# Channel attention with depthwise convolution: another order on TensorE, Gram products of two heads, norms by squares

## What was changed

The order on TensorE becomes 1x1, band of tile 4, projection, taps of tile 3, and then transposes and Gram of the block before. The projection moves to banks 2, 3 and 4, the taps of tile 3 to banks 0 and 1. VectorE runs all three tiles in rounds of one tap each and adds the residual behind round 5 of 8; in an image's last block the norms stand before the last two rounds. The channels of q and k are laid out by pairs of heads, so that one product of k (96) with q (96) covers two heads, and the Gram matrix no longer holds the norms. These come from ScalarE: a Square of each finished tile with a sum, whose reciprocals eight small products (`norm_select`) bring to the partitions where they are needed.

```diff
         def y_banks(s, alone):
-            return (4 * s, 4 * s + 2) if alone else (0, 2)
+            return (4 * s, 4 * s + 2) if alone else (2, T4O)
...
+                def squares(j, s):
+                    blk = 2 * j + s
+                    blk = blk if isinstance(blk, int) else act.snap(blk)
+                    act.wait_ge(dw_chain, (b * NBLK + j * 2 + (s + 1)) * (ND * 8))
+                    for t in range(ND):
+                        act.wait_ge(sq_done, (b * NBLK + j * 2 + s) * ND + t)
+                        nc.scalar.activation(sqj[:, :], acc[:, s, t, :], ACT.Square, accum_out=ssq[:, t, at(blk, 1)]).then_inc(sq_done, 1)
...
                 with hinted(act, 1, HB - 1) as j:
                     step(j, 0, False, False)
+                    squares(j - 1, 1)
+                    d3_evac_of(j, 0)
                     evac_transposed(j - 1, 1, False)
-                    d3_evac_of(j, 0)
...
-                    pe.wait_ge(evac_done, seq + 5)
+                    pe.wait_ge(evac_done, seq + 4)
...
-                    pe.wait_ge(d3_evac, n16 + (NBLK + 1))
+                    pe.wait_ge(t4_evac, n16 + (NBLK + 1))
...
+            def norm_select(b):
+
+                def pick(o, c0, n, k):
+                    pe.wait_ge(A["s"], b + 1)
+                    ts = [t for t in range(ND) if t * 128 < c0 + n and c0 < t * 128 + 128]
+                    for t in ts:
+                        a = 32 + c0 - 128 * t
+                        last = mm(o, shift[:, a:a + n], nrm[:, 7, t:t + 1], start=t == ts[0], stop=t == ts[-1])
+                    return last
+
+                for g in range(2):
+                    pick(ps[0:96, TR + 1, g:g + 1], 192 * g + 96, 96, g)
+                for h in range(HEADS):
+                    last = pick(ps[0:CH, TR + 1, 2 + h:3 + h], 192 * (h // 2) + 48 * (h % 2), CH, h)
+                last.then_inc(A["sel"], 1)
...
-                        if k == 1:
+                        if k == 0:
                             ge(pe, d3_evac, n16)
-                        if has_y and k < 2 and not (isinstance(j, int) and j == 0 and s == 0):
-
-                            ge(pe, ya_done if k == 0 else yb_done, n16 - NBLK)
+                        if has_y and k == 1 and not (isinstance(j, int) and j == 0 and s == 0):
+
+                            ge(pe, ya_done, n16 - NBLK)
...
-                                last = mm(ps[o:o + 64, 2 + h, :], taps3[k, tap, :],
+                                last = mm(ps[o:o + 64, h, :], taps3[k, tap, :],
...
                     ge(pe, t4_evac, n16)
+                    if has_y and not (isinstance(j, int) and j == 0 and s == 0):
+                        ge(pe, yb_done, n16 - NBLK)
...
-                    for h in range(HEADS):
-                        qk = qkt[:, c % 2, h * 96:h * 96 + 96]
-                        last = mm(ps[0:96, GR, h * 96:h * 96 + 96], qk, qk, start=False, stop=False, skip_group_check=True)
+                    for g in range(2):
+                        q, k = qkt[:, c % 2, 192 * g:192 * g + 96], qkt[:, c % 2, 192 * g + 96:192 * g + 192]
+                        last = mm(ps[0:96, GR, g * 96:g * 96 + 96], k, q, start=False, stop=False, skip_group_check=True)
                     last.then_inc(gr_done, 1)
...
-                def proj_of_last(j, s):
-                    taps_of_3(j, s)
+                def proj_and_3(j, s):
                     if has_y:
                         proj(b - 1, j, s, b * 81 + j * 10 + (5 * s + 1))
-
-                proj_of_last(0, 0)
+                    taps_of_3(j, s)
...
                 with hinted(pe, 1, HB) as j:
                     step(j, 0)
+                    proj_and_3(j, 0)
                     tg(j - 1, 1, False)
-                    proj_of_last(j, 0)
                     step(j, 1)
+                    proj_and_3(j, 1)
                     tg(j, 0, False)
-                    proj_of_last(j, 1)
...
-            def conv_tiles(b, j, s, tiles):
+            def conv_taps(b, j, s, n0, n1):
...
-                for n, tap in enumerate(TAPS):
-                    dy, dx = tap // 3, tap % 3
-                    for t in tiles:
+                for n in range(n0, n1):
+                    dy, dx = TAPS[n] // 3, TAPS[n] % 3
+                    for t in range(ND):
...
-                then(nc.vector.tensor_copy(gram[:, :, :].rearrange("p h d -> p (h d)"), ps[0:96, GR, 0:384]), "gram", b)
-                for h in range(HEADS):
-                    last = nc.vector.tensor_tensor(gtmp[:, h, :], gram[:, h, :], ident[0:96, 0:96], ALU.mult)
-                then(last, "diag", b)
-
-                nc.vector.tensor_reduce(nrm[:, 0, :], gtmp[:, :, :], AX.X, ALU.add).then_inc(A["n2"], 1)
+                dve.wait_ge(sq_done, (b * NBLK + NBLK) * ND)
+                nc.vector.tensor_reduce(nrm[:, 0, 0:ND], ssq[:, :, :], AX.X, ALU.add).then_inc(A["n2"], 1)
+                nc.vector.tensor_copy(gram[:, :, :].rearrange("p h d -> p (h d)"), ps[0:96, GR, 0:192]).then_inc(A["gram"], 1)
...
+                dve.wait_ge(A["sel"], b + 1)
+                nc.vector.tensor_copy(inv_k[:, :], ps[0:96, TR + 1, 0:2])
+                then(nc.vector.tensor_copy(inv_q[:, :], ps[0:CH, TR + 1, 2:2 + HEADS]), "inv", b)
...
                 def turn(j, s, last=False):
                     first = has_y and isinstance(j, int) and j == 0 and s == 0
-                    if first or last:
-                        conv_tiles(b, j, s, (0, 1))
-                        if first:
-                            attn_copy(b - 1)
-                            conv_tiles(b, j, s, (2,))
+                    if first:
+                        conv_taps(b, j, s, 0, 2)
+                        attn_copy(b - 1)
+                        conv_taps(b, j, s, 2, 5)
+                    else:
+                        conv_taps(b, j, s, 0, 5)
+                    if has_y:
+                        proj(b - 1, j, s, False)
+                    if last:
+                        if has_next:
+                            x_stats(b + 1, j, s)
+                        conv_taps(b, j, s, 5, 6)
                         if has_y:
-                            proj(b - 1, j, s, False)
-                        if last:
-                            if has_next:
-                                x_stats(b + 1, j, s)
-                            if has_y:
-                                y_norm(b - 1)
-                            if has_next:
-                                x_norm(b + 1)
-                            conv_tiles(b, j, s, (2,))
+                            y_norm(b - 1)
+                        if has_next:
+                            x_norm(b + 1)
+                        conv_taps(b, j, s, 6, 8)
                     else:
-                        conv_tiles(b, j, s, (0, 1, 2))
-                        if has_y:
-                            proj(b - 1, j, s, False)
+                        conv_taps(b, j, s, 5, 8)
...
-    order = np.concatenate([np.arange(CH) + h * CH + part * C for h in range(HEADS) for part in range(2)] + [np.arange(2 * C, 3 * C)])
+    order = np.concatenate([np.arange(2 * CH) + g * 2 * CH + part * C for g in range(2) for part in range(2)] + [np.arange(2 * C, 3 * C)])
```

More of the change, by code:

```diff
@@ L117, in build @@
         bias = sb0("bias", [128, 5])
-        gram = sb0("gram", [96, HEADS, 96])
-        gtmp = sb0("gtmp", [96, HEADS, 96])
-        nrm = sb0("nrm", [96, 8, HEADS])
+        gram = sb0("gram", [96, 2, 96])
+        gtmp = sb0("gtmp", [96, 2, 96])
+        sqj = sb0("sqj", [128, BLK])
+        ssq = sb0("ssq", [128, 3, NBLK])
+        shift = sb0("shift", [128, 256])
+        nrm = sb0("nrm", [128, 8, 4])
+        inv_k, inv_q = sb0("inv_k", [96, 2]), sb0("inv_q", [CH, HEADS])
         att = sb0("att", [CH, 3, HEADS, CH])
@@ L200, in build @@
         A = {k: sem("at_" + k) for k in [
-            "gram", "diag", "n2", "n", "ne", "r1", "m", "m2", "r2", "s", "rows", "tps", "nq", "mx", "sub", "exp",
-            "sum", "rs", "pad", "ptps", "pt"]}
+            "gram", "n2", "n", "ne", "r1", "m", "m2", "r2", "s", "rows", "tps", "nq", "mx", "sub", "exp",
+            "sum", "rs", "pad", "ptps", "pt", "sel", "inv"]}
+        sq_done = sem("sq_done")
+        shift_ready = sem("shift_ready")
         stats_loaded, tab_loaded, zrow_stored = sem("stats_loaded"), sem("tab_loaded"), sem("zrow_stored")
@@ L520, in _ @@
             nc.gpsimd.memset(mv[:, :, :], 0.0)
+            nc.gpsimd.memset(shift[:, :], 0.0)
             nc.gpsimd.memset(apad[:, :, :], 0.0)
@@ L683, in d3_evac_of @@
                     ge(act, v_stored[s], (b * HB + j) * 48)
-                    nc.scalar.activation(acc[:, s, 3, :].rearrange("p (a n) -> p a n", a=2), ps[:, 2:4, :], ACT.Copy).then_inc(d3_evac, 1)
+                    nc.scalar.activation(acc[:, s, 3, :].rearrange("p (a n) -> p a n", a=2), ps[:, 0:2, :], ACT.Copy).then_inc(d3_evac, 1)
                 step(0, 0, True, False)
@@ L688, in image @@
                 step(0, 1, False, False)
```

(82 more changed lines are left out.)

## What the kernel has to compute

```python
x = x + _L0_conv_ref(_gn(x), w_qkv, w_dw, w_proj, temperature)
# _L0_conv_ref:
qkv = einsum('oc,bchw->bohw', w_qkv, x)                  # 1x1: 192 -> 576 channels
qkv = conv_general_dilated(qkv, w_dw, (1, 1), ((1, 1), (1, 1)), feature_group_count=3 * c)   # depthwise 3x3
q, k, v = split(qkv, 3, axis=1)                          # each (b, 4 heads, 48, h*w)
q = _f_normalize(_custom_normalize(q))                   # t / (sqrt(sum t*t) + eps), then t / max(norm, eps)
k = _f_normalize(_custom_normalize(k))
attn = softmax(einsum('bhcn,bhdn->bhcd', q, k) * temperature)
out = einsum('oc,bchw->bohw', w_proj, einsum('bhcd,bhdn->bhcn', attn, v))
```

## The kernel as it stood

| what | value |
|---|---|
| median of three runs | 10336.9 us |
| profiled execution | 10341.21 us |
| its span | 10339.4 us |
| TensorE matmul busy | 9554.7 us (92%) |
| VectorE busy | 8890.7 us (86%) |
| ScalarE busy | 6161.9 us (60%) |
| the taps on VectorE, L1206, 3072 of them | 3717.1 us, 1279 ns each; idle before them 742.8 us, 738.9 of it for ScalarE's L666 |
| Gram products, 128x96, 8192 instructions | 877.5 us, 252 ns each |
| copy of a transposed chunk, L678, 1024 of them | 488.6 us, 491 ns each |
| eviction of the taps of tile 3, L684, 128 of them | 131.1 us, 1024 ns each |

### One profiled run, no edit

One profiled execution on the slowest core, in us unless ns is written; L12 is line 12 of the kernel. 1 busy time (PEld: TensorE's weight loads), 2 busy tenths in 40 slices (PEclk: granted clock), 3 DMA queues, 4 the chain that ended last, 5 costly groups with the idle time before them and its releaser, 6 DMA issues. The chain is left out here.

```text
span 10339.4 us, 212674 instructions
## 1 busy us (share of the span) xinstructions
PE 9554.7 (92%) x73648; PEld 4523.5 (44%) x73648; DVE 8890.7 (86%) x8728; ACT 6161.9 (60%) x6368; POOL 1675.6 (16%) x1275
## 2 busy tenths in 40 slices
PE   6999989999899899898997499999999999999999
PEld 3544444444444444444443144444444444444443
DVE  6878868778788688787775599999999999999999
ACT  2434333333334334343342199999999999999998
POOL 0000000000000000000000033333333333333333
PEclk9999989999999899899998699999999999999999
DMA  3235545455455455454444544444444444444444
GB/s 103 64 85 163 152 123 156 136 144 149 123 156 161 120 149 158 121 161 122 129 146 151 183 117 118 118 119 120 116 117 119 117 119 120 117 118 119 117 119 107
DMA packets 719861, 1331.61 MB, mean 129 GB/s; under 512 B 106800, under 2 KB 457152, under 8 KB 719120
## 3 DMA queue, kind: packets, MB, share of 16 engines
q1 hardware_dynamic: 717392, 1322.55, 47.4%
q10 hardware_dynamic: 1792, 0.01, 0.0%
q0 software_dynamic: 64, 0.07, 0.0%
HBM read 817.67 MB, written 504.57 MB: 128 GB/s over the span
## 5 line engine op out<-in xcount | busy, mean ns | idle before, releaser
L1206 DVE SCALAR_TENSOR_TENSOR acc<-pbuf,dwc,acc 128x1024 f32<-128x1024 f32 x3072 | 3717.1, 1279 | 742.8 <-ACT acc L666 738.9
L802 PE MATMUL ps<-t0b,w 64*64 64x456 f32 x10656 | 2240.0, 549 | 314.7 <-ACT t0b L735 243.7
L802 PE MATMUL ps<-zb,w3h 64*64 64x456 f32 x10656 | 2224.8, 550 | 0.0
L802 PE MATMUL ps<-zb,w 64*64 64x456 f32 x10656 | 2213.6, 543 | 0.0
L802 PE MATMUL ps<-t2b,w3t 64*64 64x456 f32 x10656 | 2187.7, 543 | 0.0
L1390 DVE SCALAR_TENSOR_TENSOR zb<-t1b,cur,zb 128x1368 f32<-128x1368 f32 x888 | 1632.2, 1838 | 0.0
L1384 DVE SCALAR_TENSOR_TENSOR zb<-xr,cur,ps 128x1368 f32<-128x1368 f32 x888 | 1449.9, 1633 | 124.9 <-PE ps L802 100.5
L802 PEld LDWEIGHTS ps<-t0b,w 64*64 64x64 f32 x10656 | 824.3, 133 | 1584.4 <-issue 1584.4
L751 ACT ACTIVATE t2b<-ps,cur 128x1368 f32<-128x1368 f32 x888 | 1244.0, 1401 | 315.9 <-PE ps L802 314.7
L735 ACT ACTIVATE t0b<-xr,cur 128x1368 f32<-128x1368 f32 x888 | 1346.2, 1516 | 72.5 <-POOL w3t L557 72.5
L802 PEld LDWEIGHTS ps<-zb,w 64*64 64x64 f32 x10656 | 900.1, 133 | 1069.2 <-issue 1068.5
(11 more groups left out here) (164 smaller groups left out, 10102.5 us busy)
## 6 DMA issues: line engine op xcount, KB each, us to landing
xr<-x_scratch SPq DMA_DIRECT2D x740, 342.0 KB, 4.9
x_scratch<-yxa SPq DMA_DIRECT2D x112, 1536.0 KB, 5.8
x_scratch<-yxb SPq DMA_DIRECT2D x224, 384.0 KB, 7.2
sxa<-in_x_dram SPq DMA_DIRECT2D x128, 512.0 KB, 5.6
v_scratch<-acc SPq DMA_DIRECT2D x512, 128.0 KB, 2.6
yxa<-in_x_dram SPq DMA_DIRECT2D x128, 512.0 KB, 6.5
va<-v_scratch SPq DMA_DIRECT2D x128, 512.0 KB, 7.4
xd<-x_scratch SPq DMA_DIRECT2D x740, 85.5 KB
```

Of the source, the lines that this page charges most:

```text
L802: return nc.tensor.matmul(o, l, r, start=start, stop=stop, **kw)
L1206: nc.vector.scalar_tensor_tensor(out=a, in0=pbuf[:, s, t, dy:dy + RB, dx:dx + W], scalar=dwc[:, t, tap:tap + 1], in1=a, op0=ALU.mult, op1= ...
```

## A guess before measuring

The prediction took TensorE to bound the kernel, VectorE close behind. 256 us for 128 blocks and net 40 us for eight images made 10337 - 296 = 10041, so 10040 us, between 9930 and 10140.

## Timing with the edit

The edit saved 3.1% of the run time.

The changed kernel takes 10014.2 us (median of four runs, 10008.1 to 10020.6) against 10339.1 us before (median of four, 10335.2 to 10346.0): ratio 0.9685, 95% interval 0.9668 to 0.9702, so 325 us faster. The prediction said 10,040 us, in a range from 9930 to 10,140.

A forecast was written before the change was run, and what follows sets the result against it.

The forecast's parts named there:

- A block gets 2.0 us shorter: First layer's blocks: 0.3 us from the coupling plus 2.4 from halved Gram products minus 0.7; 256 us for 128 blocks.
- later start: Gram phase in each block: it begins behind the band products, whose eviction ScalarE does first; a loss of 0.7 us.
- A chunk of transposes and Gram: Gram phase: a chunk goes from 1.01 us to about 0.70, held there by ScalarE's copy with two buffers; eight give 2.4.
- The rival: Squares and band eviction keep ScalarE from transposed chunks: pace stays 1.01 us, Gram begins 0.9 later, about 10,475 us; slower: 0.04.
- The coupling is worth 0.3 us: Next block's projection waits for VectorE's residual after all taps; freeing the banks in mid-taps ends that, 0.3 us per block.
- The squares cost nothing: ScalarE's three passes of about 1.1 us fall where it waits for TensorE, so they cost nothing.
- Eight images' ends bring 40 us net, by 8 us gained and 3 lost on each: Image ends: norms skip a late projection, six taps follow instead of eight, minus 8 us; fetching norms adds about 3.
- The second layer stays: The second layer, from about 5800 us on, keeps its time.

## Review

### Why the prediction was right, and where two misses cancelled

**The main cause.** The kernel went from 10339 to 10014 us because two limits of about the same height, one on each engine, were taken away together. VectorE closed a loop with TensorE: taps, residual, then the next block's 1x1 products of tile 4 and of tile 0, which waited for the residual because they write the PSUM banks that it reads, their eviction and copy by ScalarE, and the first tap again. Its length is read on VectorE's line, from one residual to the next. These are rows of the timeline of the kernel before, with the idle time ahead of the first tap:

```profile
934.97 1.21 DVE L1178 TENSOR_TENSOR yxa<-yxa,ps 128x1024 f32<-128x1024 f32 x1
...
943.31 1.28 DVE L1206 SCALAR_TENSOR_TENSOR acc<-pbuf,dwc,acc 128x1024 f32<-128x1024 f32 x1 [2.58 <-ACT acc L666]
...
975.12 1.21 DVE L1178 TENSOR_TENSOR yxa<-yxa,ps 128x1024 f32<-128x1024 f32 x1
```

975.12 - 934.97 = 40.15 us is the whole period of a block. TensorE's own work, with the Gram of each head, needed 40.13 us: that is the block with the new order and the old Gram. Halving the Gram products alone left the first limit: the kernel took 1.0007 of the time before, its first layer 52 us more and its second 34 less. The new order alone left the second limit and gave nothing in the blocks, and 130 us in all, at the images' ends. Both together gave 1.92 us a block and 325 us in all, about 200 more than the two single changes add up to. Of the new order, the place on TensorE and the banks matter most: with only the residual put back behind all taps, the changed kernel took 10088.2 us, and its blocks 38.54 us instead of 38.23.

**A block gets 2.0 us shorter.** Right: 1.92 us over pairs of blocks. The Gram was to give 2.4 us less 0.7 for its later start, 1.7; with the new order in place, halving it gave 1.90 (40.13 to 38.23 us). A chunk of transposes and Gram was put at 0.70 us and took 0.74, down from 1.01, and at every second chunk TensorE now waits 0.16 us for ScalarE's copy. The later start was put too high, at 0.7 us against 0.37: the first Gram product came 1.69 us after the first transposes instead of 1.32. The rival, in which ScalarE with its squares keeps a chunk at 1.01 us, did not come.

**The coupling is worth 0.3 us.** The step was mis-weighed. 0.3 us was the wait that TensorE showed; it did not tell that behind it stood a full limit. With the Gram alone halved TensorE's wait for the residual was 2.09 us, and the saving was gone. The sum came out right only because the change removed the coupling as well.

**The squares cost nothing.** Half right. In the blocks they are free: without them the period stays at 38.2 us. At an image's end nothing hides them, and leaving them out made the kernel 51 us faster, 6.6 us an image. There they stand ahead of ScalarE's copies of the transposed chunks, on the way from the last tap to the attention: the first Gram product came 3.92 us after the first transposes with the squares and 1.48 without.

**Eight images' ends bring 40 us net, by 8 us gained and 3 lost on each.** The net is about right, 6.8 us for each middle image, but both terms were too small. The new order alone gained 18.9 us an image there. The other side took about 12 back: 6.6 by the squares, some 5.5 by the rest. Of the rest, the small products that fetch the norms are the largest part. Over six images' ends, the way from the eviction of the bias to the next 1x1 is 11.3 us with them and 8.9 in the kernel with the order alone, and they are busy for 2.0 of these 2.4 us:

```profile
2678.92 2.01 PE L824 MATMUL ps<-nrm,shift 128*96 128x1 f32 x16
```

The last Gram phase does gain: from the first transposes to the last Gram product it takes 9.0 us without the squares, against 11.1 with the Gram of each head. The one before it brings nothing, because VectorE's statistics and last taps are the path there: TensorE, done sooner, waits 2.73 us for the statistics instead of 0.67, and from the last eviction of tile 3 to the last transposes it is 29.6 us without the squares and 28.9 with the order alone. The clock is at its lower level for much of this stretch, with the old Gram as with the new one. The windows of the changed kernel at an image's end (the granted clock is the third number from the right):

```profile
2628.00:2636.00 8.00, 3.47 (x16) 3.46 (x16) 1.88 (x7) 0.19 (x1) 0.00 (x0) 0.60 0.38 115
2636.00:2644.00 8.00, 3.73 (x16) 3.56 (x16) 3.66 (x16) 0.22 (x2) 0.00 (x0) 0.50 0.01 0
...
2650.00:2660.00 10.00, 6.35 (x33) 5.96 (x34) 1.13 (x1) 5.68 (x11) 0.00 (x0) 0.50 0.00 0
2660.00:2670.00 10.00, 5.96 (x39) 5.32 (x38) 1.48 (x8) 1.67 (x4) 0.00 (x0) 0.84 0.02 6
2670.00:2680.00 10.00, 10.00 (x35) 7.68 (x34) 0.00 (x0) 1.99 (x7) 0.00 (x0) 0.50 0.01 2
...
2690.00:2700.00 10.00, 10.00 (x36) 4.62 (x35) 4.74 (x4) 7.85 (x7) 0.00 (x0) 1.00 0.99 285
```

The level of 0.50 is 1.2 of 2.4 GHz. It came behind a wait of TensorE of 2.73 us for VectorE's statistics, which ended at 2629.32, and stayed through the 8.99 us in which TensorE waited for the last taps. The clock rose in the window from 2660 us, in which TensorE also stood idle for 3.2 us at a stretch, and was back at 0.50 in the next, although TensorE was busy throughout. The Trainium skill, TensorE: Matmul & The Clock Gate, "The HAM clock gate", says that the clock is at its lower level by default and that activity releases it; the trace agrees as far as the wait of 2.73 us and the 0.60 and 0.50 behind it go.

**The second layer stays.** Wrong: it got 47 us shorter, with not one of its instructions changed. The first layer gained 285 us of the 296 forecast; the 47 took the time below 10,040 us. In the kernel before, TensorE sat idle at nearly every turn of the second layer's loop with no releaser, 32 times in 4000 us and for 1.4 to 2.7 us each, and behind 11 of these gaps the clock fell to its lower level for a while. One of them, and its window:

```profile
7274.21 0.75 PE L802 MATMUL ps<-t0b,w 64*64 64x456 f32 x2 [2.17 <-issue]
...
7274.69 1.03 PE L802 MATMUL ps<-t0b,w 64*64 64x456 f32 x2
```

```profile
7274.00:7278.00 4.00, 3.79 (x24) 1.79 (x28) 1.28 (x3) 2.80 (x3) 0.49 (x1) 0.57 0.64 160
```

Over 4000 us of the second layer such gaps come to 63.2 us before and 1.3 after, in the lists of groups of TensorE (the second row is of the kernel after, the third of the one with the order alone):

```profile
L802 PE MATMUL ps<-t0b,w 64*64 64x456 f32 x9672 | 2032.5, 549 | 188.7 <-ACT t0b L735 123.3 <-issue 63.2 <-DVE zb L1384 2.1
```

```profile
L824 PE MATMUL ps<-t0b,w 64*64 64x456 f32 x9798 | 2049.3, 546 | 141.2 <-ACT t0b L756 132.6 <-DVE zb L1430 7.3 <-issue 1.3
```

```profile
L802 PE MATMUL ps<-t0b,w 64*64 64x456 f32 x9664 | 2028.7, 548 | 194.8 <-ACT t0b L735 126.6 <-issue 66.0 <-DVE zb L1384 2.2
```

The gaps go with the form of the Gram and not with the order: with the order alone they are there as before, and in all five kernels with the halved Gram and no products put in, none is longer than 0.8 us.

That the time of this loop depends on what stands ahead of it in TensorE's stream is shown: 160 tiny products put there moved the same stretch by 81 us. Whether their place in the code did it, or that they run, is not separated. That the 47 us of the change come from the loop's place is likely, not shown. The change takes 16 products out at each of the 12 places where `tg` stands in TensorE's code, and puts 8 in at each of the three of `norm_select`, and kernels with the Gram of each head took 4393 and 4401 us for the stretch, those with the halved one and nothing put in 4345 to 4359. But the 81 us were not of the same kind. No gap above 0.5 us stood in them; the engines had fallen into another rhythm, from some 900 us into the stretch on. There VectorE is busy for 996 of 1000 us, its `zb<-t1b` takes 2027 ns instead of 1842, GpSimd's `lik<-dif,neq` 1153 instead of 2385, and TensorE waits for VectorE's `zb` for 62.7 us in 1000, where it had waited for ScalarE's `t0b` for 34.4. The Trainium skill, Runtime: NRT & Kernel Launch, "Instruction fetch mechanics", says that a taken branch to code outside the pages at hand must fetch it first; a gap of 2.17 us without a releaser at a loop's turn agrees with it, and no run here singles the fetch out.

**What stays open.** What makes the gap at the loop's turn, and why a few products ahead of the loop change the rhythm of the second layer.

### What to carry to other kernels

When one engine is nearly always busy and a second waits only for things that follow from its own last result, measure the second engine's loop too, from one operation to the same one a turn later: if it equals the period, cutting the busy engine's work alone brings nothing. Here a saving of 2.1 us became a wait of 2.09, and only together with the new order did it count. Work that hides behind a wait in the steady blocks should be looked for again at the ends, where there is no such wait: the squares were free in the middle blocks and cost 51 us at eight ends. And compare the stages that a change does not touch: here they carried 47 of 333 us, and 81 the other way when a few products were put in.

### What was not expected of the hardware

- A wait of TensorE of 2.09 us was followed by a granted clock of 0.55 in the next 2 us and 0.80 in the 4 us after, in about every second block. Such a block took 1.3 to 1.8 us more than the 40.15 us of before, so that a kernel with fewer products had a first layer 52 us longer.
- A loop on TensorE whose code is the same took 4393, 4345 or 4427 us with other code ahead of it: gaps of up to 2.7 us without a releaser at its turn in the first case, and none above 0.7 us in the other two.
- 640 empty instructions changed neither the time nor the bytes that the instruction queue moved (7.80 MB), while 160 products took it to 7.27 MB.
